# Cross-attention and expert FFN: weight scales from column norms, one scale group, merged operand copies

**Trace summary.** One profiled execution on the slowest core, in us unless ns is written; L12 is line 12 of the kernel. 1 busy time (PEld: TensorE's weight loads), 2 busy tenths in 40 slices (PEclk: granted clock), 3 DMA queues, 4 the chain that ended last, 5 costly groups with the idle time before them and its releaser, 6 DMA issues.

```text
span 381.2 us, 6074 instructions
## 1 busy us (share of the span) xinstructions
PE 334.6 (88%) x1991; PEld 174.2 (46%) x1991; DVE 278.8 (73%) x471; ACT 246.2 (65%) x447; POOL 237.0 (62%) x268
## 2 busy tenths in 40 slices
PE   7878535958978698999999989999999999999994
PEld 7656412424444343445554534445555444444441
DVE  6999642964798687887775866976667777777772
ACT  4787541734979557657977665569776765666661
POOL 8784671521788937644888766357686664666652
PEclk9979685986999989999999999999999999999999
DMA  3992012000000001100000011000000000000000
GB/s 86 328 346 60 11 25 52 16 0 0 2 11 3 10 0 43 41 28 3 3 9 8 5 35 47 4 28 2 2 1 2 1 0 29 0 3 0 0 3 28
DMA packets 16595, 12.13 MB, mean 32 GB/s; under 512 B 5554, under 2 KB 14516, under 8 KB 16564
## 3 DMA queue, kind: packets, MB, share of 16 engines
q1 hardware_dynamic: 16564, 11.74, 10.9%
HBM read 7.74 MB, written 1.05 MB: 23 GB/s over the span
## 4 chain that ended last, share of the span: by engine, by line
PE 47%; POOL 17%; DVE 11%; issue 10%; ACT 8%; SPq 6%; DMA 0%; POOLq 0%; ACTq 0%; DVEq 0%
PE ps L1028 13%; PE ps L1030 13%; PE ps L1029 13%; POOL hl L400 9%; SPq L249 4%; POOL p_lo L311 3%; ACT hh L567 3%; DVE nmax L663 2%; SPq L239 2%; PE ps L864 2%; PE ps L927 2%; POOL xn L296 1%; ACT sg L561 1%; DVE wmaxe L707 1%; POOL rstd L319 1%
## 5 line engine op out<-in xcount | busy, mean ns | idle before, releaser
L400 POOL TENSOR_TENSOR hl<-h,hh 128x512 f16<-128x512 f32 x128 | 148.3, 1160 | 121.2 <-ACT hh L567 120.9
L797 DVE SCALAR_TENSOR_TENSOR gated<-sg,ps 128x512 f32<-128x512 f32 x117 | 80.1, 684 | 47.8 <-ACT sg L561 45.7
L561 ACT ACTIVATE sg<-ps,fac 128x512 f32<-128x512 f32 x117 | 80.0, 684 | 52.4 <-PE ps L1030 52.0
L1028 PE MATMUL ps<-xh,w 128*128 128x512 f16 x256 | 99.6, 389 | 3.2 <-DVE w L712 2.9
L1029 PE MATMUL ps<-xl,w 128*128 128x512 f16 x256 | 99.1, 387 | 0.0
L1030 PE MATMUL ps<-xh,w 128*128 128x512 f16 x256 | 98.7, 386 | 0.0
L801 DVE SCALAR_TENSOR_TENSOR h<-ps,gated 128x512 f32<-128x512 f32 x117 | 80.9, 692 | 12.9 <-DVE gated L797 0.9
L567 ACT CAST hh<-h 128x512 f16<-128x512 f32 x128 | 78.2, 611 | 6.3 <-DVE h L801 4.2
L1028 PE MATMUL ps<-hh,w 128*128 128x512 f16 x128 | 50.0, 391 | 4.4 <-POOL hl L400 3.7
L1029 PE MATMUL ps<-hl,w 128*128 128x512 f16 x128 | 49.5, 387 | 0.0
L1030 PE MATMUL ps<-hh,w 128*128 128x512 f16 x128 | 49.5, 387 | 0.0
(11 more groups left out here) (130 smaller groups left out, 376.7 us busy)
## 6 DMA issues: line engine op xcount, KB each, us to landing
w<-in_L_ffn_Wg SPq DMA_DIRECT2D x4, 512.0 KB, 8.4
w<-in_L_ffn_Wu SPq DMA_DIRECT2D x4, 512.0 KB, 8.7
w<-in_L_ffn_Wd SPq DMA_DIRECT2D x4, 512.0 KB, 9.5
q_op<-q_hi SPq DMA_DIRECT2D x48, 32.0 KB, 1.9
k_op<-k_rows SPq DMA_DIRECT2D x72, 8.0 KB
out_rows<-y_sb SPq DMA_DIRECT2D x4, 256.0 KB, 2.1
x_sb<-in_x SPq DMA_DIRECT2D x3, 256.0 KB, 7.0
q_op<-q_lo SPq DMA_DIRECT2D x24, 32.0 KB, 1.9
```

Source lines behind the costliest of these rows:

```text
L400: pool.tensor_tensor(hl[i % 4][:, :], h32[:, i % 4, :], hh[i % 4][:, :], ALU.subtract).then_inc(s_hl, 1)
L561: nc.scalar.activation(sg[i % 2][:, :], ps[:, u % 2, :], ACT.Tanh, scale=fac[:, g, 0:1]).then_inc(s_sg, 1)
L797: nc.vector.scalar_tensor_tensor(out=gated[i % 2][:, :], in0=sg[i % 2][:, :], scalar=1.0, in1=ps[:, u % 2, :], op0=ALU.add, op1=ALU.mult). ...
L1028: nc.tensor.matmul(dst, w16[:, m, e, cols], hi, start=start, stop=False)
```

**Old kernel.**

| what | value |
|---|---|
| time, median of three runs | 380.94 us |
| time of the profiled execution | 383.26 us |
| its span in the trace | 381.2 us |
| granted TensorE clock, mean | 0.948 |
| PE, DVE, ACT, POOL busy | 334.6, 278.8, 246.2, 237.0 us |
| first FFN matmul starts | 46.24 us |
| FFN output of the first chunk is taken from PSUM | 163.1 us |
| FFN output of the last chunk is taken from PSUM | 376.3 us |
| PE in the chain of waits | 47% |
| SyncE queue in the chain of waits | 6% |

**Computes.**

```python
x = x + _L0_xattn_ref(_layernorm(x), ctx, ctx, Wq, bq, Wk, bk, Wv, bv, Wo, bo)
x = x + _L0_ffn_ref(_layernorm(x), Wg, Wu, Wd)
# attention: softmax((qh @ kh.T) / sqrt(8)) @ vh per head, then @ Wo + bo
def expert_step(acc, w):
    wg, wu, wd = w
    h = jax.nn.silu(x @ wg) * (x @ wu)
    return (acc + h @ wd, None)
```

**Patch.** The scale of a weight matrix comes from column sums of squares: PE multiplies blocks of 128 columns with themselves (the upper two bytes of each float32 read as bfloat16) and adds the products of all experts in one PSUM bank, one 128x128 block for each of Wg, Wu, Wd; VectorE takes the diagonals and the same transpose and spread follow, once. There is one scale for all experts, and so no split of the FFN's sum at expert 4. These 96 matmuls stand in the prologue between the attention's, in place of eight warming transposes there, and 12 more warming transposes stand around the spread. The keys of chunk 1 are masked into the operand by GpSimd; the copies of chunks 2 and 3 take both batches in one call (12 calls for keys, 12 for queries a chunk). The high and low probabilities of batch 1 go to FFN buffers. The key parts of chunks 1 to 3 are both made by VectorE. Next chunk's norm and query pieces stand earlier among the units, and ScalarE takes the FFN's output from PSUM.

```diff
-            for c in range(1, NC):
-                for b in range(CB * c, CB * c + CB):
-                    key_operand(b)
-                sp.wait_ge(s_qch, c)
-                sp.wait_ge(s_qcl, c)
-                for b in range(CB * c, CB * c + CB):
-                    query_operand(b)
+            def query_operands(c):
+                sp.wait_ge(s_st_ps, R * CB * c)
+                sp.wait_ge(s_qch, c)
+                for r in range(R):
+                    for to in (0, 64):
+                        sp.dma_start(q_op[to:to + 32, :, r, :].bitcast(F32), q_hi[32 * r:32 * r + 32, :, :].bitcast(F32)).then_inc(s_qop, 16)
+                sp.wait_ge(s_qcl, c)
+                for r in range(R):
+                    sp.dma_start(q_op[32:64, :, r, :].bitcast(F32), q_lo[32 * r:32 * r + 32, :, :].bitcast(F32)).then_inc(s_qop, 16)
+            for c in range(1, NC):
+                if c >= 2:
+                    key_operands(c)
+                query_operands(c)
...
+            pool.wait_ge(s_kl, R)
+            for h in range(2):
+                key_operand(CB, h)
             root2(0)
+            for h in range(2):
+                key_operand(CB + 1, h)
...
-            for e in range(2):
-                weights_max(e)
+            for r in range(R):
+                key_parts(r)
             norm_out(0)
-            weights_max(2)
             residual(0)
             norm2(0)
-            weights_max(3)
...
+            def weight_norms():
+                dve.wait_ge(s_gr_ps, 1)
+                nc.vector.tensor_tensor(gated[0][:, 0:3 * P].rearrange("p (m f) -> p m f", m=3), ps[:, GRAM_BANK, 0:3 * P].rearrange("p (m f) -> p m f", m=3),
+                                        ident[:, :].unsqueeze(1).to_broadcast([P, 3, P]), ALU.mult).then_inc(s_gd, 1)
+                dve.wait_ge(s_gd, 1)
+                nc.vector.tensor_reduce(wnorm[:, :], gated[0][:, 0:3 * P].rearrange("p (m f) -> p m f", m=3), AX.X, ALU.add).then_inc(s_wn, 1)
...
-                    if c == 0 and k in (1, 3, 5, 7):
-                        weights_max(EA + (1, 3, 5, 7).index(k))
-                    if c == 0 and k == 7:
-                        weights_top(1)
-                    if c == 0 and k == 9:
-                        weights_top_all(1)
-                    if c == 0 and k == 10:
-                        factors(1)
...
+            def weight_gram(n, m):
+                pe.wait_ge(s_w[n][m], 16)
+                for k in range(2 * FT):
+                    w = w_top[:, m, 2 * (F * 2 * n + P * k) + 1:2 * (F * 2 * n + P * k) + 2 * P:2]
+                    mm = nc.tensor.matmul(ps[:, GRAM_BANK, P * m:P * m + P], w, w, start=(n == 0 and m == 0 and k == 0), stop=(n == E // 2 - 1 and m == 2 and k == 2 * FT - 1))
...
-                    if c == 0 and k == 8:
-                        weights_top_T(1)
-                    if c == 0 and k == 9:
-                        weights_top_spread(1)
```

More of the change, by code:

```diff
@@ L17 @@
 X_SCALE = 256.0
-W_TOP = 2.0 ** 13
-H_SCALE = 0.25 / (W_TOP * X_SCALE) ** 2
+W_TOP = 2.0 ** 15
+H_TOP = 2.0 ** 8
+H_SCALE = 0.5 * H_TOP / (W_TOP * X_SCALE) ** 2
 def build(nc, x, ctx_in, Wq, bq, Wk, bk, Wv, bv, Wo, bo, Wg, Wu, Wd, out):
@@ L87, in build @@
         q_lo = sb("q_lo", [P, CB, LQ], F32R)
-        k_rows = sb("k_rows", [P, R, B, LK], F32R)
+        k_rows = sb("k_rows", [P, B, R, LK], F32R)
         v_part = [sb(f"v_part{n}", [P, B, PAIRS, 32], BF16) for n in range(3)]
         v_ones = sb("v_ones", [P, 2, 32], BF16)
-        q_op = [sb(f"q_op{i}", [P, R, LQ], F32R) for i in range(2)]
-        k_op = [sb(f"k_op{i}", [P, R, J * LK], F32R) for i in range(2)]
+        q_op = sb("q_op", [P, CB, R, LQ], F32R)
+        k_op = sb("k_op", [P, CB, R, J * LK], F32R)
         nmax = sb("nmax", [P, T, R, J])
@@ L99, in build @@
         oT = r_sum
[L101 to L106, removed]
+        wnorm = sb("wnorm", [P, 3])
+        wnormd = sb("wnormd", [3, 4])
+        wexp = sb("wexp", [P, 3])
+        wscale = sb("wscale", [P, 3])
+        fac = sb("fac", [P, 8])
         shift1 = sb("shift1", [P, 4])
@@ L113, in build, with p_part @@
         hl = [sb(f"hl{u}", [P, CH], F16) for u in range(4)]
-        yA = sb("yA", [P, CH])
         yT = sb("yT", [P, CH])
         y_sb = [sb(f"y_sb{i}", [P, CH]) for i in range(2)]
+        w_top = w32[:, :, :, :].rearrange("p m e f -> p m (e f)").bitcast(BF16)
+        def p_part(parts, b, r):
+            if b == 1:
+                return (hh, hl)[parts][r][:, :]
+            return (p_hi, p_lo)[parts][:, r, :]
         ctxT = h32[0:DC + 1, 0:2, :].rearrange("p a f -> p (a f)").rearrange("p (b m k) -> p b m k", b=B, m=2)
@@ L130, in build @@
         SH0_BANK = ((6, 0, 6, 0), (1, 2, 1, 2))
[L131 to L132 removed]
+        KR_BANK = (4, 7, 0, 6)
+        GRAM_BANK = 5
         S_BANK = (SC_BANK, 7)
@@ L162, in build @@
                                                     sem("wo_loaded"), sem("bo_loaded"), sem("bq_loaded"))
-        s_w = [sem(f"ffn_weights_loaded{n}") for n in range(E // 2)]
+        s_w = [[sem(f"{m}_weights_loaded{n}") for m in ("gate", "up", "down")] for n in range(E // 2)]
         s_ident, s_cst, s_krow, s_vz, s_vone, s_np, s_mask = (sem("identity_set"), sem("constants_set"), sem("key_rows_set"), sem("values_cleared"),
@@ L168, in build @@
         s_kh0, s_kl0, s_vsb = sem("first_k_hi_ready"), sem("first_k_lo_ready"), sem("values_copied")
-        s_ms1, s_sh1, s_ya = sem("ln1_minus_mean"), sem("ln1_shift"), sem("first_experts_out")
-        s_kh, s_kl, s_kop = sem("k_hi_ready"), sem("k_lo_ready"), [sem(f"k_operand_ready{i}") for i in range(2)]
+        s_ms1, s_sh1 = sem("ln1_minus_mean"), sem("ln1_shift")
+        s_kh, s_kl, s_kop, s_kc = sem("k_hi_ready"), sem("k_lo_ready"), [sem(f"k_operand_ready{i}") for i in range(2)], sem("chunk_keys_copied")
         s_v1, s_vr, s_v2, s_v3 = sem("v_part1"), sem("v_residue"), sem("v_part2"), sem("v_part3")
@@ L175, in build @@
         s_qc_ps, s_qch, s_qcl = sem("chunk_q_in_psum"), sem("chunk_q_hi_ready"), sem("chunk_q_lo_ready")
-        s_qop = [sem(f"q_operand_loaded{i}") for i in range(2)]
+        s_qop = sem("chunk_queries_copied")
         s_s_ps, s_nm, s_nmh, s_nml = sem("scores_in_psum"), sem("max_ready"), sem("max_hi"), sem("max_parts")
@@ L231, in _, with key_operands @@
             rows(3)
[L233 to L245, removed]
+            def key_operands(c):
+                sp.wait_ge(s_st_ps, R * CB * c)
                 for j in range(J):
@@ L408, in _ @@
                     if c + 2 < NC:
-                        if k == OFF[c][0] + 13:
+                        if k == OFF[c][0] + 6:
                             root(4 * c + 8, 4 * c + 12, c + 4)
-                        for t, s in enumerate((13, 14, 19, 20)):
+                        for t, s in enumerate((7, 8, 13, 14)):
                             if k == OFF[c][0] + s:
@@ L460, in first_query_high @@
                 act.wait_ge(s_q_ps, R * b + r + 1)
-                nc.scalar.activation(q_op[b][0:96, r, :], ps[0:96, Q0_BANK[b][r], 0:LQ], ACT.Identity, bias=bq_op[0:96, r:r + 1]).then_inc(s_qh, 1)
+                nc.scalar.activation(q_op[0:96, b, r, :], ps[0:96, Q0_BANK[b][r], 0:LQ], ACT.Identity, bias=bq_op[0:96, r:r + 1]).then_inc(s_qh, 1)
             def query_high(c):
                 act.wait_ge(s_qc_ps, c)
-                for i in range(2):
-                    if c > 1:
-                        act.wait_ge(s_qop[i], 192 * (c - 1))
+                if c > 1:
+                    act.wait_ge(s_qop, 192 * (c - 1))
                 nc.scalar.activation(q_hi[:, :, :], ps[:, QC_BANK[c], :].rearrange("p (b q) -> p b q", q=LQ), ACT.Identity,
@@ L506, in weight_high @@
             def weight_high(m, e):
-                nc.scalar.activation(w16[:, m, e, :], w32[:, m, e, :], ACT.Copy, scale=wscale[:, e // EA, m:m + 1]).then_inc(s_wh, 1)
+                nc.scalar.activation(w16[:, m, e, :], w32[:, m, e, :], ACT.Copy, scale=wscale[:, m:m + 1]).then_inc(s_wh, 1)
             act.wait_ge(s_kT_ps, 1)
-            nc.scalar.activation(k_rows[0:96, :, 0:CB, :], ps[0:96, K0_BANK, :].rearrange("p (r b k) -> p r b k", r=R, b=CB),
+            nc.scalar.activation(k_rows[0:96, 0:CB, :, :], ps[0:96, K0_BANK, :].rearrange("p (b r k) -> p b r k", r=R, b=CB),
                                  ACT.Copy, scale=SCALE).then_inc(s_kh0, 1)
@@ L536, in _ @@
             rows_T(1)
+            query_high(1)
             rows_high(0)
@@ L543, in _ @@
             rows2(1)
+            act.wait_ge(s_ws, 1)
+            weight_high(0, 0)
+            rows_high(1)
+            for m in range(1, 3):
+                weight_high(m, 0)
             act.wait_ge(s_fac, 1)
[L545 to L548, removed]
             def gate(i, u):
-                g = i % UN // FT // EA
                 act.wait_ge(s_g, i + 1)
@@ L558, in gate @@
                 if i < SILU:
-                    nc.scalar.activation(sg[i % 2][:, :], ps[:, u % 2, :], ACT.Silu, scale=fac[:, g, 7:8]).then_inc(s_sg, 1)
```

(135 more changed lines are left out.)

142 lines of the change are left out of this document (48 added, 94 removed).

**Forecast.** PE was taken as the bound from the second chunk on, with the gain in the prologue and first chunk's FFN: 380.9 - 10.4 - 5 - 3 - 3 + 1.5 = 361 us, 8 in 10 between 353 and 370.

**After the run.** Faster: a run takes 5.7% less time than it did.

| | kernel before | changed kernel |
|---|---|---|
| median | 381.22 us (380.29 to 383.14, 4 runs) | 359.90 us (359.62 to 360.07, 4 runs) |
| ratio, 95% interval | | 0.9434 (0.9397 to 0.9471) |
| span of the profiled execution | 381.2 us | 358.1 us |
| granted clock, mean | 0.948 | 0.992 |
| first FFN matmul | 46.46 us | 45.89 us |

The change makes the kernel 21.3 us faster. Medians are over all executions of a kernel, ratios over those within 1.5% of its fastest. The first FFN matmul of the kernel before starts at 46.46 us in its trace; 46.24 us, the number in the first table, is the start of its weight load. The first place to look is where the 23.1 us between the two spans lie. The view of the tile of transposed outputs, for the changed kernel, gives the start of the first and of the last of its four writes.

What follows compares the result with a forecast made beforehand.

Steps and rivals of the forecast that it cites:

- the kernel gains only in its first chunk: From the second chunk on PE is busy 19.74 of 20 us, nothing expected; first chunk takes 116.9 us against 71.1.
- 10.4 us of PE's wait for the query copies: Before chunk 1's first scores: queries land near 48 us, before PE asks at about 51; 10.4 us saved.
- PE's waits for the second group's maxima: First chunk's FFN: PE's waits for weight maxima, 3.2 and 1.9 us, go with the second scale group; 5 us saved.
- eight reductions off VectorE: Prologue and first units, four each of about 1.74 us: half replaced or hidden, so 3 us saved.
- the four in the prologue: Four of the eight VectorE reductions, ahead of batch 1's norm; counted within the 3 us for all eight.
- the 96 weight products: PE in the prologue: about 0.1 us each, 10 us, against gaps and eight transposes; 1.5 us counted as exposed.
- The way to a slower kernel: Prologue matmuls cost 0.235 us each, all 22.6 us in path, only 10.4 us returns: about 393 us; slower given 0.03.
- the low clock of 0.77 between 80 and 100 us: First chunk's FFN: low clock follows PE's stops; 20 us at 0.77 lose 4.6 us, 3 us counted as saved.

**Why the prediction was right, and where it was not.**

The main cause of the gain is that two things no longer hold up PE in the first chunk's FFN, and each is worth 9 to 12 us: the wait for query copies that queued behind the key copies, and the second scale group (that of experts 4 to 7), with its round trips between PE and VectorE and its four reductions on VectorE. With the keys of chunk 1 masked by GpSimd instead of copied, and nothing else changed in the old kernel, the stretch from the first gate activation to the first chunk's output fell from 115.1 to 103.5 us. With the second scale group taken out alone it fell to 103.9 us, and with both to 94.4 us; the changed kernel has 93.8 us. By the times, these three kernels took 0.9755, 0.9715 and 0.9507 of the old one's (9.3, 10.9 and 18.8 us less), and the changed kernel 0.9434 (21.6 us less). The last 2.8 us between 0.9507 and 0.9434 are within the noise of the two ratios.

- That the kernel gains only in its first chunk, since PE is the bound behind it: right. The three later chunks took 213.2 us before and 212.8 us after.
- That 10.4 us of PE's wait for the query copies come back, because the queries land near 48 us and are asked for near 51: right. They landed by about 48.3 us and were used at 49.99 without a wait. With the keys masked and the 24 query copies kept, PE's wait fell from 10.4 to 1.3 us, the time by 9.3 us and the stretch by 11.6 us.
- That PE's waits for the second group's maxima are worth 5 us: about right. With the group's whole chain (reductions, transpose, spread, factors) put back into the changed kernel and its reductions cut to 8 columns, the kernel took 366.4 us against 359.9 (5.4 us more by the ratios), and the stretch was 6.0 us longer, with the lower clock behind the stops in it. The profile before listed 3.2 and 1.9 us of waits, and 0.8 us more ahead of the shifted scores, under no releaser.
- That eight reductions off VectorE give 3 us, as half of their time was hidden or replaced: this is the step that failed. The four among the units cost 4 to 5 us by themselves: put back alone, read by nobody, they took the changed kernel to 365.6 us (4.7 us more by the ratios) and made the stretch 4.3 us longer. They were not hidden, since VectorE's list runs in order and a 1.74 us reduction sits ahead of the row maxima that free PE's next score bank. PE's waits for these maxima rose from 0.5 to 5.1 us, 2.0 us of it in place of waits for the low part of h, and the clock between 62 and 80 us fell from 1.00 to 0.91.
- That the four in the prologue give something too: they gave little that shows. The first FFN matmul came at 45.89 us instead of 46.46, with the weight products' cost in it. VectorE took up batch 1's sums earlier, at 33.52 instead of 35.13 us, but PE's own list then held the result up, as the timeline of the changed kernel shows:

```profile
35.31 0.42 DVE L683 TENSOR_TENSOR r_sum<-ps,r_sum 128x256 f32<-128x256 f32 x1
...
36.53 1.13 PE L877 MATMUL ps<-xnT,wq_sb 128*128 128x512 f32 x2 [1.56 <-ACT xnT L462]
...
39.52 0.61 PE L917 MATMUL ps<-wo_sb,r_sum 128*128 128x128 f32 x4
```

  The output projection of batch 1 had its operand at 35.7 us and ran at 39.52 us, behind the queries of chunk 1 (which waited 1.56 us for ScalarE), the last weight products and the value rows; before, it ran at 37.40 us. Whether another order would keep the 2 us was not tried.
- That the 96 weight products cost about 0.1 us each, with 1.5 us exposed: the price was too high. Eight of them take 0.46 us of weight loading, and all 96 take 5.9 us, about 0.06 us each:

```profile
18.22 0.46 PEld L930 LDWEIGHTS ps<-w 128*128 128x128 bf16 x8 [0.24 <-DVE nmax L665]
18.22 0.64 PE L930 MATMUL ps<-w 128*128 128x128 bf16 x8
```

  The way to a slower kernel, 0.235 us for each of them and all in the path, is thereby ruled out. How much of them was exposed was not measured by itself; together with the lighter load on VectorE the prologue became 0.6 us shorter.
- That the low clock of 0.77 between 80 and 100 us gives 3 us back on its own: it is no separate gain. The clock there was 1.00 in the changed kernel and also in the old kernel without the second scale group, which kept its 10.0 us wait for the queries. So the low clock of that stretch came with that group's stops, and its price is inside what the group measured.

So the sum, 361 us, came within 1.1 us of the measured 359.9 partly by luck in how it was split. It had 5 us for the second group's waits and 3 us each for the clock and for eight reductions. Taken together these 11 us are what the second group alone was worth (11.2 us of the stretch, 10.9 us of the time), but the clock was meant to pay for the query wait too and the reductions for the prologue as well. The 1.5 us set against that met a prologue that did not become longer.

The Trainium skill, "VectorE: DVE Perf Modes", section "The perf-mode tier table", says that a reduction runs only in the slowest mode of VectorE. This case's traces agree in that the time grows evenly with the elements: 0.68 us for 512 a partition, 1.22 us for 1024 and 1.74 us for 1536, all in float32; no run here reduces another type. At 1.74 us the maxima over one expert's weights are, with the reciprocals of 1.75 us, the longest entries in VectorE's list.

**What to carry to other kernels.**

When two engines pass work back and forth in order, price an instruction by what stands behind it in its engine's list, and not by that engine's busy share: four reductions of 1.74 us, 7 us of work, cost 4 to 5 us although VectorE without them was busy for only 25.4 of the 34 us between 46 and 80 us. A copy call has a price in the queue that did not follow its size here (0.65 us with 64 KB, 0.63 us with 32 KB, 0.73 us for the key calls of 8 KB), so merge calls, or make a small operand on an idle engine, before the first use that cannot wait. And compare stretches between two marks in the traces, not only whole times; it separates a gain in one stage from a drift in another.

**What the hardware showed that was not expected.**

The granted clock in the prologue differs from trace to trace in the old kernel and its variants, and hardly in the changed one. Between 21 and 48 us it was 0.82 in the kernel before, 0.82 with the keys masked, 0.76 without the second group and 0.63 with both edits, each in one execution; in the changed kernel it was 1.00, and 0.99 to 1.00 in the three kernels made from it. The rows above show that PE then has 283 matmuls in this stretch; in the other four it has 185 to 203. The first FFN matmul came at 46.46, 49.77, 47.35 and 52.51 us in the first four, last where the clock was lowest but otherwise not in its order, and at 45.89 us in the changed kernel.

Over whole executions the mean clock of the old kernel was 0.940 to 0.962 and its times 379.7 to 385.4 us; for the changed kernel it was 0.991 to 0.994, with 359.6 to 360.1 us. But a steady prologue is not enough for steady times: with only the four reductions put back, where the prologue's clock was 1.00 as well, the times were 362.7 to 366.5 us at mean clocks of 0.979 to 0.995. The weight products and the reordered prologue came together and were not run apart, so that they keep the prologue's clock up is argued and not shown by a run of its own. What it is worth in time is open too: the kernel with both edits and the changed one differ by 2.8 us by the ratios, and their intervals overlap.

The clock also fell after the stops in the FFN. Between 46 and 62 us it was 0.89 in the changed kernel, behind its 2.6 us wait for the low part of h, and four FFN matmuls in a row then started 0.43 us apart instead of 0.215:

```profile
56.47 0.63 PE L1029 MATMUL ps<-xh,w 128*128 128x512 f16 x1
56.90 0.63 PE L1030 MATMUL ps<-xl,w 128*128 128x512 f16 x1
57.32 0.63 PE L1031 MATMUL ps<-xh,w 128*128 128x512 f16 x1
57.75 0.63 PE L1029 MATMUL ps<-xh,w 128*128 128x512 f16 x1
```

These are the two levels, 1.2 and 2.4 GHz. The Trainium skill, "TensorE: Matmul & The Clock Gate", Part 1, has the same pair for matmuls of 512 columns, 426.7 and 215.7 ns from start to start, and says that the array's clock is throttled by default and released by activity; the trace agrees with the two numbers. A wait of PE can therefore cost more than its own length: these four matmuls took 0.86 us more than at the other level.
